# The opening of an adapter kernel: six of eight y groups before h, high parts out of PSUM, loads in another order, a product with zeros

### What is the reference?

```python
W = weights[condition]                                  # one 64x64 table per batch, of 16
y = jnp.einsum('bct,bcd->bdt', x, W)                    # 64 x 64 x 1024
base = jnp.einsum('bsi,oi->bso', y, W_org)
q = jnp.einsum('bi,ki->bk', y.mean(axis=1), Wq)
scores = jnp.einsum('bk,ek->be', q, lora_keys) / math.sqrt(K)
coeffs = jax.nn.softmax(scores, axis=-1)                # 8 experts
h = jnp.einsum('bsi,eir->bser', y, lora_down)
delta = jnp.einsum('be,bser,ero->bso', coeffs, h, lora_up)
return x + base + delta
```

### What was edited?

- The queue loads `x2` and `x3` among the table rows, and the four tables ahead of `down`. The values that choose a table row are read one step ahead.
- Down pieces 0 and 1 are loaded and split in two halves each (eight issues in place of two). Down pieces 2 and 3 and tile 5 are loaded before `up` 0 and 1.
- Six y groups (0, 1, 2, 4, 6, 3) are made before the first `h` product; group 5 follows after its first four products, group 7 after the first quarter of `h`.
- For groups 0, 2, 4 and 6 ScalarE takes the high part straight out of PSUM, and VectorE's copy comes after it. The first four `h` products wait for high parts only.
- The low parts of down pieces 2 and 3 are made by VectorE in place of GpSimd. The first splits of `up` move behind the softmax, and six sums of the second round's y groups move into that round.
- Twelve products of zeros run on TensorE ahead of its first real instruction. Their result is not used.

```diff
+        FIRST = (0, 1, 2, 4, 6, 3, 5, 7)
+        BY_DVE = (0, 2, 4, 6)
+        BY_ACT = (1, 3, 5, 7)
+        BEFORE = {6: 0, 3: 1, 5: 2, 7: 4, 8: 6, 9: 3}
...
+            def load_down_half(n, r, done):
+                for e in range(EP):
+                    sp.dma_start(raw_half(n, r)[:, e, :, :],
+                                 lora_down[EP * n + e].rearrange("(k p) r -> p k r", k=KC)[:, 4 * r:4 * r + 4, :]
+                                 ).then_inc(done, 16)
...
-            load_cw(0, (0,))
+            row_0 = row(0)
+            row_1 = row(1)
+            load_row(0, row_0)
             load_x(2)
-            load_cw(1, (0,))
+            row_2 = row(2)
+            load_row(1, row_1)
             load_x(3)
-            load_cw(2, (0,))
-            load_down(0)
-            load_cw(3, (0,))
-            load_down(1)
+            row_3 = row(3)
+            load_row(2, row_2)
+            load_row(3, row_3)
+            load_down_half(0, 0, down_loaded[0])
+            load_down_half(1, 0, down_loaded[1])
+            load_down_half(0, 1, down_rest_loaded)
+            load_down_half(1, 1, down_rest_loaded)
             sp.dma_start(wq_raw[:, :], wq).then_inc(wq_loaded, 16)
...
             load_down(2)
-            load_up(0)
-            load_up(1)
             load_down(3)
             load_x(5)
             load_cw(5)
+            load_up(0)
+            load_up(1)
...
@@ GpSimd
-            split_down(2)
-            split_down(3)
...
@@ ScalarE
+                if n in BY_DVE:
+                    act.wait_ge(y_done, made(n))
+                    copy(yq[0][:, 0:4, i * P:(i + 1) * P], y_bank(n).rearrange("p (k n) -> p k n", k=4), y_hi[0])
+                    return
...
-            copy_y(0)
             split_y(0)
-            copy_y(2)
+            copy_y(1)
             split_y(2)
-            split_down(0)
-            copy_y(4)
             split_y(4)
-            copy_y(6)
             split_y(6)
-            split_down(1)
-            for t in range(4):
-                split_y(2 * t + 1)
+            split_down_half(0, 0)
+            split_down_half(1, 0)
+            split_y(1)
+            copy_y(3)
+            split_y(3)
+            copy_y(5)
+            split_down_half(0, 1)
+            split_down_half(1, 1)
+            split_y(5)
+            copy_y(7)
+            split_y(7)
             split_down(2)
...
@@ VectorE
+            nc.vector.memset(gs[:, 0, 0, :], 0.0).then_inc(zero_ready, 1)
...
                 gate_sums(q)
+                if q == 0:
+                    split_down(2)
...
                 split_z(q)
+                if q == 0:
+                    split_down(3)
                 if more:
-                    if q == 0:
-                        split_up(P1, 1)
-                        dve.wait_ge(tu_lo, 1)
-                        sub(U11, U12, U11, tu_sum)
-                        split_up(P5, 2)
                     sum_y(n)
                     sum_y(n + 1)
...
                 scale_h(q, 1)
-                if more:
+                if q == 0:
+                    split_up(P1, 1)
+                    dve.wait_ge(tu_lo, 1)
+                    sub(U11, U12, U11, tu_sum)
+                    split_up(P5, 2)
+                elif more:
                     sum_y(n + 2)
                     sum_y(n + 3)
...
@@ TensorE
+                    if q == 0 and a == 0 and r == 0 and m == 0:
+                        for i, (s, w) in enumerate(PASSES):
+                            if i == 1:
+                                make_y(5)
+                                pe.wait_ge(y_lo[0], 4)
+                            elif i == 2:
+                                pe.wait_ge(down_lo[0], 1)
+                            for k in range(4):
+                                nc.tensor.matmul(bank[:, m, :], down[w][:, k, col:col + P], yq[s][:, k, :],
+                                                 start=(k == 0 and i == 0), stop=False, skip_group_check=True)
+                        continue
...
+            pe.wait_ge(zero_ready, 1)
+            for n in range(12):
+                nc.tensor.matmul(w_ps[:, 0, 0:P], gs[:, 0, 0, :], gs[:, 0, 0, :], start=True, stop=True)
             pe.wait_ge(first_steps, 4)
             pe.wait_ge(keys_loaded, 16)
             nc.tensor.transpose(keys_ps, keys_sb[:, :], ident[0:E, 0:E]).then_inc(keys_turned, 1)
-            for n in range(8):
+            for n in FIRST[:6]:
                 make_y(n)
...
                         if m == 0 and q == 0:
+                            make_y(7)
                             make_gate()
```

More of the change, by code:

```diff
@@ L160, in adaln_ffn @@
         down_loaded = [sem(f"down_loaded_{n}") for n in range(DP)]
+        down_rest_loaded = sem("down_rest_loaded")
         wq_loaded = sem("wq_loaded")
+        zero_ready = sem("zero_ready")
         up_loaded = [sem(f"up_loaded_{n}") for n in range(EC)]
@@ L200, in adaln_ffn @@
         scores_ready = sem("scores_ready")
-        smax_ready = sem("smax_ready")
+        soft_steps = sem("soft_steps")
         sdiff_ready = sem("sdiff_ready")
         sexp_ready = sem("sexp_ready")
-        ssum_ready = sem("ssum_ready")
-        srec_ready = sem("srec_ready")
         coef_ready = sem("coef_ready")
@@ L264, in b_sum, with made, tile_made @@
             return bs[n][:, :, :].rearrange("p k (a d) -> p k a d", a=4)
+        FIRST = (0, 1, 2, 4, 6, 3, 5, 7)
+        BY_DVE = (0, 2, 4, 6)
+        BY_ACT = (1, 3, 5, 7)
+        BEFORE = {6: 0, 3: 1, 5: 2, 7: 4, 8: 6, 9: 3}
+        def made(n):
+            return FIRST.index(n) + 1 if n < 8 else n + 1
+        def tile_made(t):
+            return max(made(2 * t), made(2 * t + 1))
         def copied(n):
@@ L269, in copied, with down_half, raw_half @@
                 return y_copied, n - 3
-            return (y_copied, y_copied_dve)[n % 2], n // 2 + 1
+            if n in BY_DVE:
+                return y_copied_dve, BY_DVE.index(n) + 1
+            return y_copied, BY_ACT.index(n) + 1
         def y_bank(n):
             if n < 8:
-                return (y_ps, x_ps, w_ps)[(n // 2) % 3][:, n % 2, :]
+                return (y_ps, w_ps)[n in (2, 4, 5, 7)][:, n not in (0, 6, 2, 5), :]
             return y_ps[:, n % 2, :]
+        def down_half(s, n, r):
+            return down_piece(s, n)[:, :, 4 * r:4 * r + 4, :]
+        def raw_half(n, r):
+            return raw_piece(n)[:, :, 4 * r:4 * r + 4, :]
         U11, U12 = up_raw[:, 0:2, 0, :], up_raw[:, 0:2, 1, :]
@@ L292, in load_x @@
                 if t >= 4:
-                    sp.wait_ge(y_done, 2 * (t - 3))
+                    sp.wait_ge(y_done, tile_made(t - 4))
                 sp.dma_start(x_sb[:, i, :], x_v[t, :, :]).then_inc(x_loaded[i], 16)
@@ L368, in store_out, with row, load_row @@
                 sp.dma_start(out_rows[pair(p), h][:, n * N:(n + 1) * N], blk[p % 3][:, b, :]).then_inc(out_stored[p % 3], 16)
+            def row(t):
+                return sp.value_load(cond_sb[0:1, BT * t:BT * t + 1], min_val=0, max_val=NCOND - 1)
+            def load_row(t, which):
+                sp.dma_start(cw_sb[0:C, t, 0, :], cond_w[which, :, :]).then_inc(cw_loaded[t], 16)
+            def load_down_half(n, r, done):
[3 more added lines that the diff above has]
+                                 ).then_inc(done, 16)
             load_x(0)
@@ L500, in turn_cw @@
                 if t >= 3:
-                    pool.wait_ge(y_done, 2 * (t - 2))
+                    pool.wait_ge(y_done, tile_made(t - 3))
                 pool.tensor_copy(cws[:, t % 3, :, :, :],
                                  cw_sb[:, i, :, :].rearrange("p b (d h) -> p b h d", h=2)).then_inc(cw_ready, 1)
[L505 to L509, removed]
             def add_xz(b):
@@ L561, in copy, with row, load_row @@
                 nc.scalar.activation(dst, src, ACT.Copy).then_inc(done, 1)
-            def load_cw(t, b):
-                which = act.value_load(cond_sb[0:1, BT * t + b:BT * t + b + 1], min_val=0, max_val=NCOND - 1)
-                act.dma_start(cw_sb[b * C:(b + 1) * C, t % 4, b, :], cond_w[which, :, :]).then_inc(cw_loaded[t % 4], 16)
+            def row(t):
+                return act.value_load(cond_sb[0:1, BT * t + 1:BT * t + 2], min_val=0, max_val=NCOND - 1)
+            def load_row(t, which):
+                act.dma_start(cw_sb[C:2 * C, t, 1, :], cond_w[which, :, :]).then_inc(cw_loaded[t], 16)
             def copy_y(n):
                 t, r = n // 2, n % 2
-                act.wait_ge(y_done, n + 1)
+                act.wait_ge(y_done, made(n))
                 if n >= 8:
@@ L588, in split_down, with split_down_half @@
                 copy(down_piece(0, n), raw_piece(n), down_hi)
+            def split_down_half(n, r):
+                if r == 0:
+                    act.wait_ge(down_loaded[n], 16 * EP)
+                else:
+                    act.wait_ge(down_rest_loaded, 16 * 2 * EP)
+                copy(down_half(0, n, r), raw_half(n, r), down_hi)
             def split_z(q):
@@ L662, in _ @@
```

(100 more changed lines are left out.)

### Where does the old version spend its time?

The page is one execution under the profiler, slowest core; times in us unless marked ns, Lnnn a source line. Parts: engine busy times, 40 slices in busy tenths (PEclk is TensorE's granted clock), DMA queues, the critical chain, the costliest instruction groups (busy, mean ns, idle before and its releaser), DMA issues.

```text
span 721.3 us, 10640 instructions
## 1 busy us (share of the span) xinstructions
PE 705.7 (98%) x3385; PEld 591.5 (82%) x3385; DVE 494.8 (69%) x808; ACT 241.7 (34%) x466; POOL 122.7 (17%) x110
## 2 busy tenths in 40 slices
PE   5999999999999999999999999999999999999997
PEld 5877888888888888888888877888888888888876
DVE  3889466566575674674666898676767777677774
ACT  4347244244353362441543732112222222111220
POOL 1600000000000000000000023333233332333350
PEclk9999999999999999999999999999999999999999
DMA  8887584672763753532452746666677666666732
GB/s 249 235 248 224 168 233 177 179 237 103 219 213 126 230 164 119 162 136 60 132 189 81 284 164 182 226 220 233 234 233 233 219 234 219 220 208 215 270 124 89
DMA packets 100890, 138.61 MB, mean 192 GB/s; under 512 B 18778, under 2 KB 69986, under 8 KB 98018
## 3 DMA queue, kind: packets, MB, share of 16 engines
q1 hardware_dynamic: 100496, 137.85, 59.8%
q10 hardware_dynamic: 338, 0.07, 0.0%
HBM read 82.32 MB, written 55.57 MB: 191 GB/s over the span
## 4 chain that ended last, share of the span: by engine, by line
PE 88%; DVE 5%; issue 3%; DMA 2%; SPq 1%; ACT 1%; DVEq 0%; POOL 0%; ACTq 0%
PE x_ps L1355 22%; PE w_ps L1355 17%; PE x_ps L1292 11%; PE h_ps L1258 11%; PE x_ps L1258 11%; PE w_ps L1292 8%; PE y_ps L1233 7%; PE w_ps L1343 1%; DMA down_raw<-in_L_ffn_lora_down_dram 1%; DVE tb_l L801 1%; DVE blk L804 1%; SPq L309 1%; DVE up_raw L801 1%; DVE ysum L816 1%; DVE tu_l L801 0%
## 5 line engine op out<-in xcount | busy, mean ns | idle before, releaser
L523 POOL TENSOR_TENSOR blk<-blk,blkx 128x512 f32<-128x512 f32 x60 | 93.3, 1557 | 276.0 <-DMA blkx<-in_x_dram 161.0
L804 DVE TENSOR_TENSOR blk<-w_ps,blk 128x512 f32<-128x512 f32 x96 | 66.0, 689 | 66.4 <-PE w_ps L1292 32.1
L1355 PE MATMUL x_ps<-tb_h,ba_h 128*128 128x512 f32 x256 | 100.1, 391 | 0.8 <-DVE ba_l L801 0.4
L1355 PE MATMUL x_ps<-tb_l,ba_h 128*128 128x512 f32 x256 | 99.7, 389 | 0.0
L1355 PE MATMUL x_ps<-tb_h,ba_l 128*128 128x512 f32 x256 | 99.7, 389 | 0.0
L561 ACT ACTIVATE ba_h<-bs 128x512 fp32r<-128x512 f32 x64 | 38.1, 626 | 125.5 <-DVE bs L801 125.5
L1355 PE MATMUL w_ps<-tb_h,ba_h 128*128 128x512 f32 x192 | 74.9, 390 | 0.0
L1355 PE MATMUL w_ps<-tb_l,ba_h 128*128 128x512 f32 x192 | 74.8, 389 | 0.0
L1355 PE MATMUL w_ps<-tb_h,ba_l 128*128 128x512 f32 x192 | 74.7, 389 | 0.0
L804 DVE TENSOR_TENSOR blk<-x_ps,blk 128x512 f32<-128x512 f32 x64 | 42.5, 683 | 35.7 <-PE x_ps L1355 35.7
L816 DVE TENSOR_REDUCE ysum<-y_full 128x8 f32<-128x512 f32 x64 | 41.6, 680 | 36.2 <-ACT y_full L561 36.2
(11 more groups left out here) (97 smaller groups left out, 1384.0 us busy)
## 6 DMA issues: line engine op xcount, KB each, us to landing
x_sb<-in_x_dram SPq DMA_DIRECT2D x32, 512.0 KB, 4.4
y_dram<-y_full SPq DMA_DIRECT2D x64, 256.0 KB, 2.9
yb<-y_dram SPq DMA_DIRECT2D x32, 512.0 KB, 7.3
out_dram<-blk SPq DMA_DIRECT2D x64, 256.0 KB, 3.8
blkx<-in_x_dram SPq DMA_DIRECT2D x30, 512.0 KB, 7.2
r_dram<-blk SPq DMA_DIRECT2D x56, 256.0 KB, 2.4
blk<-r_dram SPq DMA_DIRECT2D x14, 1024.0 KB, 6.7
t_dram<-st SPq DMA_DIRECT2D x16, 448.0 KB, 3.8
```

The lines of the kernel that those rows point to most:

```text
L523: pool.tensor_tensor(blk[p % 3][:, b, :], blk[p % 3][:, b, :], blkx[:, h, n, :], ALU.add).then_inc(x_added, 1)
L804: nc.vector.tensor_tensor(dst, a, b, ALU.add).then_inc(done, 1)
L1355: mm = nc.tensor.matmul(bank, ba[s][n][:, k, :], tb[w][n][:, k, :], start=(first and k == 0 and i == 0), stop=(k == 3 and i == 2), skip_gr ...
```

### How long did it take before?

| | us |
|---|---|
| time, median of 3 | 722.35 |
| lowest, highest | 721.07, 723.28 |
| time of the profiled execution | 723.07 |
| span of the profiled execution | 721.3 |
| TensorE busy (matmuls) | 705.7 (98%) |
| VectorE busy | 494.8 (69%) |
| ScalarE busy | 241.7 (34%) |
| GpSimd busy | 122.7 (17%) |

### Did it help?

New time over old: 0.9968, so close to no change.

The changed kernel takes 719.65 us (median of 7 executions, 718.68 to 721.46), the kernel before 721.85 us (median of 7, 721.06 to 723.28). The ratio is 0.9968 with a 95% interval of 0.9954 to 0.9982: faster by 2.2 us, where 3.7 us were forecast.

What follows compares the result with a forecast made beforehand. TensorE, busy for 98% of the span, was taken to bound the kernel; 2.0 us from the opening and 1.7 us from the scores' waits summed to 3.7 us, so 718.6 us, range 716.2 to 721.4 us.

Steps and rivals of the forecast that it cites:

- What is won at the opening reaches the end whole: Whole kernel: after the opening TensorE's work is fixed, so a gain there should reach the end; net about 2 us.
- the 2.0 us that the sum had for the opening: Start of h: begin near 14 us, from 17.88 us; of these 3.9 us two handed back for y groups 5 and 7.
- Slow running at the first work goes: First sixteen y matmuls: 3.76 us against 1.95 us later, at least 1.8 us slow; products with zeros should remove much.
- The waits of 0.8 and 1.3 us at the scores go, because GpSimd gives down pieces 2 and 3 to VectorE: Scores and softmax: without GpSimd beside VectorE both come earlier and TensorE's waits mostly go, about 1.7 us.
- The strongest way to a slower kernel: Load queue and up products: eight half-piece issues delay loads, late up splits cost some 5 us: 724.7 us; slower: chance 0.05.

### Why was the prediction right in its direction and too high in its size?

The main cause of the measured 2.2 us is the reordering of the work between the scores and the up products, not the faster opening. The kernel before with this reordering alone (up splits behind the softmax, down piece 3 and tile 5 loaded ahead of up, six y sums moved into the second round) took 718.93 us against 721.59 us, 2.7 us less, with GpSimd's work left where it was. The changed kernel without the reordering, so with the new opening only, took 722.98 us, 1.3 us more than the kernel before; where these 1.3 us go stays open.

The traces show what the reordering does first. In the kernel before, the gate's scores left TensorE at 33.75 us, but VectorE had two up splits, a difference and two sums ahead of the softmax and began it at 39.3 us; with the splits behind the softmax it begins at 32.6 us. The reordering also takes four sums (2.46 us) from among VectorE's splits for the up products. How the 2.7 us divide between the softmax, the sums and the loads was not measured.

**"What is won at the opening reaches the end whole": wrong.** This is the step that failed, and with it the 2.0 us that the sum had for the opening. It was drawn from TensorE's 98% busy share, an average over the kernel. In the first 80 us loads and VectorE set the time as much as TensorE does. There its lead was taken back in three places:

- The forecast had h (y times down) begin near 14 us and keep a net lead of 2 us after paying for the two y groups put behind the begin. h began at 14.75 us, from 17.88 us, but at its second quarter 0.1 us of lead was left (26.81 against 26.93 us). The two y groups cost 1.69 us, less than the 2 us forecast; the other 1.3 us are waits and gaps in the first quarter of h, a term that the forecast put at nothing. The chain of waits runs there through the low part of down: 1024 columns of it took VectorE 3.48 us beside GpSimd, and 1.28 us with GpSimd idle.
- Once the scores' waits were gone, TensorE came to y group 12 at 39.9 us and waited 2.2 us for x of tile 6, which was issued at 34.0 us behind four stores. In the profiled execution the granted clock then fell to 0.50. From the start of y group 12 to that of y group 14 it took 8.93 us there and 7.33 us in a kernel where the wait was 1.5 us and the clock stayed at 1.00: 1.6 us more. The six other executions of the changed kernel were 1.6 to 2.5 us shorter in span than this one, so it isn't shown that this fall is the rule, and the median of 719.65 us may well hold none of it.
- Loading tile 6 ahead of the stores removed the wait and gained 0.1 us. In that trace TensorE then waited in the up products, where the chain runs through VectorE's up splits and differences, and the opening was 1 us slower, which stays unexplained. Leaving out seven eighths of VectorE's four differences of up blocks gained 0.7 us at most alone, and 1.95 us together with the early load (717.70 us).

**"Slow running at the first work goes": right, and worth nothing.** The first sixteen y instructions took 2.02 us in place of 3.76 us, and the tables came about 2 us sooner, as forecast. Without the products of zeros the changed kernel took 719.52 us, with them 719.65 us. The tables set the pace of the following groups, and what was left went into the wait for tile 6.

**"The waits of 0.8 and 1.3 us at the scores go, because GpSimd gives down pieces 2 and 3 to VectorE": right in the effect, wrong in the cause.** Both waits are gone. But with the two pieces left on GpSimd and only the order changed the time was 718.93 us, with them on VectorE 718.98 us. The forecast read the 2.64 us of yg and missed the rows behind it: the subtraction zs, which took 2.36 us beside GpSimd's second one and held back the product that makes the scores (0.8 us), and the splits between the scores and the softmax. Moving the two pieces to VectorE in the old order was not run.

**The term that was missing.** TensorE also stalls in the up products behind these waits, and the forecast has no term for it. From y group 14 (with 15 the last that TensorE makes in the first round) to y group 16 (the first that it makes in the second, behind the up products) it needs 26.30 us at the least that any trace shows; the kernel before took 28.86 us, the changed kernel 26.41 us. These 2.45 us are no gain by themselves: the changed kernel came to y group 14 0.54 us later than the kernel before, held by tile 6 and the clock, and where TensorE came early the stalls were back, 28.24 us with the reordering alone and 28.10 us with tile 6 loaded earlier. What counts is when y group 16 starts: 79.37 us before, 77.46 us in the changed kernel, 75.04 us with the reordering alone.

**The sum.** The 3.7 us held 2.0 us for the opening, which gave nothing, and 1.7 us for the waits, where the reordering gave 2.7 us. Whether the new opening on top of the reordering costs anything is not shown: 719.65 against 718.98 us is a ratio to the kernel before of 0.9968 against 0.9964, and the intervals overlap. So that the time fell between 716.2 and 721.4 us is in part luck: the larger term failed, and the smaller one came out larger for a reason that the forecast did not name.

**The strongest way to a slower kernel** was that eight half-piece issues delay the queue and that the up splits, now behind the softmax, come late and hold the up products for some 5 us. The kernel was not slower, but part of this is real. The first low part of up came at 35.92 us in place of 33.27 us, and the up products wait for VectorE once TensorE is early: 28.10 us from y group 14 to 16 with tile 6 loaded earlier, 26.30 us with the differences cut as well, so 1.8 us and not 5 us. In the changed kernel's own trace the wait for tile 6 hides this. The 724.7 us given for this way do not follow from its terms; 718.6 and 5 us make 723.6 us.

### What carries over to other kernels?

A lead won at the start is worth what the next engine or load leaves of it: before pricing it, follow it to the next two waits that it will meet, here a load issued behind stores and the splits for the next stage. Where two limits lie side by side, mending one shows little (0.1 and 0.7 us), and only both together show the size (1.95 us). And when an engine in the middle serves both a short chain that others wait for and long preparations, look at what stands ahead of the short chain in its queue: here a reordering that, among other moves, takes two splits and a difference, 3.8 us of work, from ahead of the softmax gained 2.7 us, and the changes to the opening gained nothing.

### What did the hardware show that was not expected?

- VectorE's subtraction of 1024 columns in two halves took 1.28 us with GpSimd idle and 3.48 us beside GpSimd's subtractions. GpSimd was slower too: three subtractions of 512 columns took it 4.93 us there, a single one 1.28 us at 24.86 us.
- In the kernel before, the granted clock reads 1.00 from the start, also where the first sixteen y instructions take 3.76 us in place of 1.95 us. The row that should show slow running did not; the instructions' own durations did.
- A wait of 2.24 us was enough for the granted clock to go to 0.50 in the profiled execution of the changed kernel; waits of 1.5 and 1.3 us at the same place in other kernels left it at 1.00. In the opening two shorter waits did it, 1.57 and 1.22 us with 1.13 us of work between them (0.50 from 12 to 14 us, with tile 6 loaded earlier), where waits of 1.01 and 0.78 us in the changed kernel left it at 1.00.
